# Two row sums moved into a unit, evictions put ahead of operand rests, half a comparison moved

**Trace summary.** How to read it: one execution, slowest core, us unless ns; L and a number is a source line. 1 busy time by engine, 2 the same in 40 slices (tenths; PEclk the granted TensorE clock), 3 DMA queues, 4 the chain that set the end, 5 groups by cost and what they waited for, 6 DMA issues and landing times. The chain is left out here.

```text
span 2606.3 us, 33359 instructions
## 1 busy us (share of the span) xinstructions
PE 2569.8 (99%) x12792; PEld 2125.6 (82%) x12792; DVE 1607.3 (62%) x2256; ACT 758.9 (29%) x1104; POOL 874.3 (34%) x886
## 2 busy tenths in 40 slices
PE   7999999999999999999999999999999999999999
PEld 6888888888888888888887887888788788878887
DVE  6555445545455466655656546775887687676667
ACT  4333333333333332211213112222322322232222
POOL 1244434444444313424334233222222322222223
PEclk9999999999999999999999999999999999999999
DMA  5133333444544429779688696775577568645654
GB/s 168 66 118 129 123 139 113 120 126 128 134 113 126 128 98 328 248 254 307 219 294 267 241 304 217 274 258 206 210 268 240 198 226 289 220 169 222 236 196 137
DMA packets 286025, 511.94 MB, mean 196 GB/s; under 512 B 132944, under 2 KB 181200, under 8 KB 272080
## 3 DMA queue, kind: packets, MB, share of 16 engines
q1 hardware_dynamic: 285904, 510.35, 57.7%
HBM read 406.73 MB, written 103.55 MB: 196 GB/s over the span
## 5 line engine op out<-in xcount | busy, mean ns | idle before, releaser
L430 PE MATMUL ps<-XCh,WU 128*128 128x512 f32 x1512 | 589.6, 390 | 8.0 <-DVE U L1300 5.4
L431 PE MATMUL ps<-XCl,WU 128*128 128x512 f32 x1512 | 588.3, 389 | 0.0
L432 PE MATMUL ps<-XCh,WU 128*128 128x512 f32 x1512 | 588.3, 389 | 0.0
L740 POOL TENSOR_TENSOR hh<-C 128x512 f32<-128x512 f32 x108 | 152.1, 1408 | 805.0 <-ACT C L936 805.0
L731 POOL TENSOR_TENSOR UTl<-hh,UTh 128x512 fp32r<-128x512 f32 x216 | 294.6, 1384 | 337.0 <-ACT UTh L899 337.0
L430 PE MATMUL ps<-WD,UTh 128*128 128x512 f32 x864 | 338.4, 392 | 11.0 <-DVE res L1236 9.8
L430 PEld LDWEIGHTS ps<-XCh,WU 128*128 128x128 f32 x1512 | 283.8, 188 | 71.7 <-DVE U L1300 7.1
L432 PE MATMUL ps<-WD,UTl 128*128 128x512 f32 x864 | 337.4, 391 | 0.0
L431 PE MATMUL ps<-WD,UTh 128*128 128x512 f32 x864 | 337.4, 390 | 0.0
L432 PEld LDWEIGHTS ps<-XCh,WU 128*128 128x128 f32 x1512 | 283.8, 188 | 58.8
L431 PEld LDWEIGHTS ps<-XCl,WU 128*128 128x128 f32 x1512 | 283.9, 188 | 58.6
(11 more groups left out here) (137 smaller groups left out, 3766.4 us busy)
## 6 DMA issues: line engine op xcount, KB each, us to landing
WU<-wu_dram SPq DMA_DIRECT2D x108, 1792.0 KB, 7.3
WD<-wd_dram SPq DMA_DIRECT2D x216, 512.0 KB, 5.3
xT_dram<-stage SPq DMA_DIRECT2D x56, 256.0 KB, 5.0
stage<-xT_dram SPq DMA_DIRECT2D x56, 256.0 KB, 8.7
xt<-L_attn_hidden_states SPq DMA_DIRECT2D x32, 256.0 KB, 2.6
x_dram<-rc SPq DMA_DIRECT2D x32, 256.0 KB, 2.0
wu_dram<-stage SPq DMA_DIRECT2D x64, 128.0 KB, 2.2
wu_dram<-bl SPq DMA_DIRECT2D x64, 128.0 KB, 2.1
```

What stands on the lines that cost most here:

```text
L430: pe.matmul(dst, lh, rh, start=start, stop=False, skip_group_check=True)
L431: pe.matmul(dst, lh, rl, start=False, stop=False, skip_group_check=True)
L432: return pe.matmul(dst, ll, rh, start=False, stop=stop, skip_group_check=True)
L740: pool.tensor_tensor(hh[:, s % 2, u, 1], C21[:], C22[:], ALU.mult).then_inc(hh2_ok, 1)
```

**Old kernel.**

- time, median of 3 (lowest, highest): 2607.0 us (2605.84, 2608.86)
- profiled execution: time, span: 2608.08 us, 2606.3 us
- granted TensorE clock: 0.998
- TensorE busy: 2569.8 us (99%)
- VectorE busy: 1607.3 us (62%)
- ScalarE, GpSimd busy: 758.9 us, 874.3 us
- DMA: 511.94 MB, mean 196 GB/s

**Task.**

```python
x = x + attn_block(layernorm(x))      # retention, then silu(gate)*y @ down_w (1408 hidden)
h = silu(layernorm(x) @ w_gate) * (layernorm(x) @ w_up)      # 512 -> 2048
a = abs(h.reshape(B, S, I // 4, 4))
h = h * (among the two largest of its four)
x = x + h @ w_down                                           # 2048 -> 512
```

**Patch.** Three pieces, all in VectorE's queue. In macros 0 to 3 the first pair of row sums, which stood at the end of unit 8, is made in the middle of unit 9, between the evictions C22 and C12; the second pair stays at the end of unit 9. At the ends of macros 4, 5 and 6 no rest (before: one) stands ahead of the four evictions. In the first unit of macros 5, 6 and 7 the third comparison and the three sums of wins that follow it come after the eviction C21 and not before C12.

```diff
             def compare(q):
                 need(dve, kept, 4 * q)
                 dve.wait_ge(ab_ok, q + 1)
-                for m in range(1, 4):
-                    first = 1 + m * (m - 1) // 2
-                    dve.tensor_tensor(cmp[:, first:first + m], ab[:, 0:m], ab[:, m:m + 1].broadcast_to([P, m, TOK]),
-                                      ALU.is_ge).then_inc(cmp_ok, 1)
+                for m in (1, 2):
+                    compare_with(m)
+
+            def compare_with(m):
+                first = 1 + m * (m - 1) // 2
+                dve.tensor_tensor(cmp[:, first:first + m], ab[:, 0:m], ab[:, m:m + 1].broadcast_to([P, m, TOK]),
+                                  ALU.is_ge).then_inc(cmp_ok, 1)
+
+            def compare_rest(q):
+                compare_with(3)
                 dve.wait_ge(cmp_ok, 3 * q + 2)
                 dve.tensor_tensor(cmp[:, 0], cmp[:, 1], cmp[:, 2], ALU.add).then_inc(win_ok, 1)
...
                     if u % 2 == 0:
                         compare(q)
+                        if u or place_in_macro(s):
+                            compare_rest(q)
...
             def select_late(s, u):
+                if s - 1 >= SEL0 and u == 0 and place_in_macro(s) == 0:
+                    compare_rest(2 * (s - 1 - SEL0))
...
                 select_early(s, u)
+                if macro < 4 and f == SUMS_UNITS[1]:
+                    row_sums(macro + 1, 0)
                 dve.wait_ge(prod_ps, 7 * n + 6)
...
-                    if f in SUMS_UNITS:
+                    if f in SUMS_UNITS and (macro >= 4 or f == SUMS_UNITS[1]):
                         row_sums(macro + 1, SUMS_UNITS.index(f))
                 if n + 1 in MACRO_FIRST and n + 1 < UNITS:
-                    first = 4 if macro < 4 else 1
+                    first = 4 if macro < 4 else 0
```

**Forecast.** TensorE was taken to bound the kernel in the two MLPs, with gain only from its short stops on VectorE. 4.3 + 6.6 + 1.4 - 1.0 = 11.3 us gave 2596 us, between 2592 and 2601.5.

**After the run.** New time over old: 0.9944, so faster.

| | before | after |
|---|---|---|
| time, median of six | 2607.51 us (2605.84 to 2608.86) | 2592.73 us (2592.36 to 2593.65) |
| ratio of the times, 95% interval | | 0.9944 (0.9931 to 0.9957) |
| span of the profiled execution | 2606.3 us | 2590.6 us |

The account below looks back on a forecast made before the run.

Parts of the forecast that it names:

- the gain of the row sums: First MLP: sums placed after their rows have landed end TensorE's three stops for U2, all 4.3 us counted.
- what the weights give back: Three boundaries: down products running without the pause need weights sooner, so about 1 us of the gain comes back.
- the delay of C12: Moved sums delay only C12 and C21, by two to four us; two down products stand before those banks' next use.
- The evictions put ahead of the rest: Macro ends: first eviction starts about 2.2 us sooner, leaving a stop of about 0.2 us; three times 2.2, 6.6 us.
- The fourth of the stops on `res`: Of 9.2 us in four stops, three fit the macro boundaries and one was forecast to stay.
- Half of the comparison moved behind C21: First unit: moving half the comparisons away should end the three stops for C12, 1.4 us.
- The strongest rival: Delayed C12 and C21 stop TensorE 4 us in four macros, late weights cancel boundary gains: about 2618 us; slower given 0.02.

**Why the prediction was right in sum, and what it missed.**

The main cause of the measured outcome: TensorE sets the time, and it no longer stops for VectorE around the ends of the macros. Before, from 1,040 to 2,560 us, it stopped 5.4 us in four stops for U2, the first eviction of a unit, 7.1 us in three for the evictions into `res`, and 1.4 us in three for the eviction C12; after, 0.5 us in all for `res`. The three moved pieces account for 12.6 of the 15.7 us between the two traces. The forecast was 2596 us in a range of 2592 to 2601.5, and 2592.73 us were measured, 0.7 us above the lower end: 14.8 us less where 11.3 were forecast. Way and range held; the gain of the row sums was put too low, what the weights give back a little too low, the delay of C12 too high, and two things stood in no term.

- **The row sums, forecast 4.3 us.** The mechanism was right, though not whole: VectorE stood waiting for rows on their way back from DRAM, with U2 behind that wait; in the traces that keep the old order the late sum then takes 1.24 to 2.35 us and ends 1.08 us after a GpSimd instruction that was under way when it began (at all ten such stops, two of them in macro 4), so GpSimd adds to the stop; no run moved GpSimd's work to test this. With the sums moved alone the kernel took 2601.32 us against 2609.63 (0.9966, 0.9954 to 0.9979), its stops on U2 were gone, and the ends of macros 1 to 3 became 5.67 us shorter, 5.82 in the changed kernel. The step that was mis-sized is "I count all 4.3 us": it took a stop to cost the wait that is listed. TensorE's timeline of the kernel before around one such stop shows why it is more:

```profile
1400.97 0.39 PE L432 MATMUL ps<-XCh,WU 128*128 128x512 f32 x1
1402.40 0.50 PE L430 MATMUL ps<-XCh,WU 128*128 128x512 f32 x1 [1.04 <-DVE U L1300]
1402.73 0.39 PE L431 MATMUL ps<-XCl,WU 128*128 128x512 f32 x1
...
1403.66 0.40 PE L432 MATMUL ps<-XCh,WU 128*128 128x512 f32 x1
1403.98 0.49 PE L430 MATMUL ps<-XCh,WU 128*128 128x512 f32 x1
1404.31 0.39 PE L431 MATMUL ps<-XCl,WU 128*128 128x512 f32 x1
```

  The wait is counted from the modelled end of the last matmul, but these matmuls normally start 0.23 us apart while each lasts 0.39. Start to start the stop is 1.43 us, 1.20 over the normal step. Then come 0.33, 0.32 and 0.33 us: the late VectorE holds up C22 too, too briefly for the list of waits. That makes 1.5 us for a stop listed with 1.04, and the two stretches with such a stop became 1.57 and 1.67 us shorter.

- **The moved sums delay C12 by two to four us, and nothing waits for it.** That nothing waits held; the size was too large. The two sums take 1.37 and 2.20 us, but C12 has to wait for its product anyway: in unit 9 of macro 3 it starts 4.13 us after C22, and with all sums at the end of the unit it started 2.72 us after it. The delay is 1.4 us there.

- **The evictions put ahead of the rest, forecast 6.6 us less 1.0 us given back for weights that come late.** Start to start the stop at each of the three ends fell from 2.76 us to 0.55, 2.2 us each as forecast. The net of the three ends in the changed kernel is 3.24 + 1.85 + 1.81 = 6.90 us; 1.61 of that is the clock, told below, and 5.29 us remain against 5.6. What came back was a wait for weights, as forecast, 1.3 us and not 1.0: about a dozen matmuls later one waits for its down weights and starts 0.51 to 0.73 us after the one before it, where 0.23 is normal. The fourth of the stops on `res` was near the kernel's end and stayed, as forecast. The Trainium skill, "SBUF — State Buffer", section "SBUF: two separate sides", says that a VectorE operation with two SBUF inputs and a GpSimd operation that reads SBUF lock each other out. The traces agree: the rest ahead of the evictions, with two SBUF inputs, began at each of the three ends 0.5 us into a GpSimd instruction and ended 1.1 us after it, 2.30 us in all, where such a rest took 1.21 us alone, while the four evictions, with one input from PSUM, took 2.47 us beside GpSimd both before and after. So the one rest that stood in front of the evictions cost nearly as much as two.

- **Half of the comparison moved behind C21, forecast 1.4 us.** Right by the traces: the three stops on C12 are gone, 0.33 + 0.34 + 0.77 = 1.44 us, and 1.43 with this piece alone, though its time (0.9995, 0.9981 to 1.0009) can't tell it from nothing.

- **In no term: the clock, 1.61 us.** After one of the three stops of 2.4 us, at the end of macro 4, TensorE ran at half its clock for a while in the profiled execution of the kernel before; after an equal stop at the end of macro 5 it did not. Its busy time by stretch there (us from and to, length, then busy time and count of TensorE, weight loads, VectorE, ScalarE, GpSimd, the granted clock, the DMA share and GB/s):

```profile
1838.40:1841.90 3.50, 3.50 (x11) 2.68 (x10) 3.50 (x5) 0.72 (x1) 0.00 (x0) 0.52 0.15 60
2082.30:2085.80 3.50, 3.46 (x15) 2.90 (x16) 3.50 (x5) 1.22 (x2) 0.43 (x1) 1.00 0.31 128
```

  At 0.52 the matmuls start 0.43 us apart and not 0.23. Of the twelve stops of 2.4 us in the four traces that have them, two were followed by this, at a cost of 1.61 and 1.62 us; a stop of 3.50 us on U2, in the trace of the kernel with the comparison alone, was followed by it too (granted clock 0.50). The Trainium skill, "TensorE: Matmul & The Clock Gate", section "What's actually happening", has two levels, 1.2 and 2.4 GHz, the lower after idleness; the traces agree with the levels (0.50 to 0.52 and 1.00) and show the fall behind a stop. Why one stop of 2.37 us is followed by it and the next is not stays open.

- **In no term: a stop that came and went, 1.52 us.** In macro 4, where the row sums were not moved, the kernel before had a stop of 1.0 us on U2 in its trace, a third line of its waits from 1,600 us on that the forecast did not price:

```profile
PE ps L430 <- DVE U L1300: 1.0, 1, 1.0
```

  It was absent in the changed kernel, and also with the sums in the middle of the unit alone, with the evictions alone and with the comparison alone, which touch nothing there; it was present with all sums at the end of the unit. Where the rows came 5.08 and 5.11 us after VectorE ran idle, a GpSimd instruction was under way, the sum took 2.14 and 2.11 us, and TensorE stopped; where they came after 3.97 to 4.54 us, the sum took 1.23 us and nothing stopped. So it belongs to the arrival of the rows in that execution, not to the edit.

So of 15.7 us between the traces, 5.82 + 5.29 + 1.44 = 12.6 us are the three pieces' effect (alone they gave 5.67, 5.47 without the clock, and 1.43 us, together 12.6 too), and 1.61 + 1.52 = 3.1 us happened to be in the trace of before; that the measured gain is above the forecast is in part this chance. The interval of the ratio, 11 to 18 us, is too wide to tell 12.6 from 15.7. Nor is the effect the same in every execution: against the trace with the comparison alone, where the same old order of the sums stopped TensorE for 8.0 us and not 4.3, these ends are 6.3 us longer, and the moved sums would be worth 12.1 us and not 5.8. The strongest rival, that the moved sums make TensorE stop for C12 and C21 and that late weights take back the gain at the boundaries, did not come: no stop on C12 or C21, and listed waits for weights of 1.4 us where they were 1.1.

**What to carry to other kernels.**

Read a short stop of the bounding engine from start to start of its instructions, not from the list of waits: here listed waits of 4.3 us were worth 5.8. A wait for data in an in-order queue is paid by whatever stands behind it, so put it after the landing; any such place served, the middle of a unit or its end. Before the last tens of a per cent are put down to an edit, look whether the stops in question are the same in several executions: here the stops on U2 in the first MLP, with their code untouched, went from 3.3 to 8.0 us.

**What the runs showed of the hardware that was not expected.**

The stops behind a late read-back grow in steps, not evenly: 0, 1.03, 2.27 and 3.50 us for waits of 7.21, 7.3 to 7.8, 9.0 to 9.6 and 10.60 us. The steps are those of GpSimd's instructions: a sum that began while one of them ran ended 1.08 us after it, and at the first step rows at 7.21 us came ahead of GpSimd's start at 7.27 us, rows at 7.29 us behind it. A stop of 2.4 us now and then costs another 1.6 us at half clock (2 of 12), the longest one, 3.50 us, cost 4.92 us more than before's 1.03 us stop in its stretch. The same sum on VectorE (128 by 1024) took 1.21 to 1.23 us when it began with GpSimd still, and up to 2.35 us when a GpSimd instruction had begun first.
